# Cosine attention: the steps of the late small network, each one place later in the order of TensorE and ScalarE

### What is the reference?

```python
def _L1_xattn_ref(Q, K, V, ...):          # Q = layernorm(x), K = V = ctx
    Qn, Kn, Vn = layernorm1(Q), layernorm1(K), layernorm1(V)
    q, k, v = split_heads(Qn @ wq), split_heads(Kn @ wk), split_heads(Vn @ wv)
    attn = einsum('bhqd,bhkd->bhqk', l2norm(q), l2norm(k))
    out = einsum('bhqk,bhkd->bhqd', attn, v)
    x = Q + merge_heads(out) @ wo
    h = gelu(layernorm2(x) @ w1 + b1)     # the small network, 128 -> 512 -> 128
    return x + h @ w2 + b2
```

### Which lines change?

On PE, steps 0, 1 and 2 of the small network move one place later within batch 1, and step 3 (the third chunk) moves from the end of batch 1 to batch 2, between the key projection and `attend`. ScalarE's copies move with them: that of step 2 is now its last action in batch 1, behind the square root of the query norms, and that of step 3 comes in batch 2 behind the copy of the keys. Steps 4 and 5, the GELU, and the lists of VectorE, GpSimd and the DMA queue stay.

```diff
 (PE)
                     project(*ahead, "k")
+                if b == 2 and has_prev:
+                    mlp(g.prev(), 3)
                 if b > 0:
                     attend(g, b - 1)
...
                     project(*ahead, "v")
-                if b == 1 and has_prev:
-                    mlp(g.prev(), 0)
                 if b == 2 and has_next:
                     context(g.next())
                 through_wo(g, b, more)
                 if b == 1 and has_prev:
-                    mlp(g.prev(), 1)
+                    mlp(g.prev(), 0)
                 if more:
                     project(*ahead, "q")
                 if b == 1 and has_prev:
-                    mlp(g.prev(), 2)
+                    mlp(g.prev(), 1)
                 if b == 2 and has_next:
                     queries_input(g.next())
                 turn_queries(g, b, more)
                 if b in (1, 3) and has_prev:
-                    mlp(g.prev(), 3 if b == 1 else 5)
+                    mlp(g.prev(), 2 if b == 1 else 5)
 (ScalarE)
                     keys(*ahead)
+                if b == 2 and has_prev:
+                    mlp(g.prev(), 3)
                 key_value(g, b)
                 if more:
                     norms(*ahead, "k")
-                if b in (1, 2) and has_prev:
-                    mlp(g.prev(), 0 if b == 1 else 4)
+                if b == 2 and has_prev:
+                    mlp(g.prev(), 4)
                 if b == 3 and has_prev:
                     gelu(g.prev())
-                if b == 1 and has_prev:
-                    mlp(g.prev(), 1)
                 if b == 2 and has_next:
                     context(g.next())
+                if b == 1 and has_prev:
+                    mlp(g.prev(), 0)
                 if more:
                     squares(*ahead, "q")
                 if b == 1 and has_prev:
-                    mlp(g.prev(), 2)
+                    mlp(g.prev(), 1)
...
                     norms(*ahead, "q")
                 if b == 1 and has_prev:
-                    mlp(g.prev(), 3)
+                    mlp(g.prev(), 2)
```

### Where does the old version spend its time?

How to read it: one execution, slowest core, us unless ns; L and a number is a source line. 1 busy time by engine, 2 the same in 40 slices (tenths; PEclk the granted TensorE clock), 3 DMA queues, 4 the chain that set the end, 5 groups by cost and what they waited for, 6 DMA issues and landing times.

```text
span 2236.2 us, 48345 instructions; the slowest of 8 cores (2214.8 to 2236.2 us)
## 1 busy us (share of the span) xinstructions
PE 1980.3 (89%) x19652; PEld 1459.0 (65%) x19652; DVE 1549.4 (69%) x3905; ACT 1056.8 (47%) x1598; POOL 442.9 (20%) x506
## 2 busy tenths in 40 slices
PE   5999999699999997999999999999973768678699
PEld 3666666577777775777777777777742335455498
DVE  3777776577767766877777777777738768657544
ACT  2555555333333333666666666666641534324321
POOL 2122121000000002222223222223212016213100
PEclk9999999699999998999999999999985876585599
DMA  6000000000000000000000000000000000000100
GB/s 192 9 8 11 8 8 6 23 1 1 1 1 1 1 1 9 6 6 4 4 5 4 4 4 7 4 4 1 2 1 38 0 17 1 19 12 1 38 1 10
DMA packets 15399, 26.71 MB, mean 12 GB/s; under 512 B 4677, under 2 KB 10676, under 8 KB 14668
## 3 DMA queue, kind: packets, MB, share of 16 engines
q1 hardware_dynamic: 14084, 23.27, 3.4%
q10 hardware_dynamic: 1096, 0.37, 0.1%
HBM read 23.10 MB, written 0.52 MB: 11 GB/s over the span
## 4 chain that ended last, share of the span: by engine, by line
PE 47%; DVE 20%; ACT 7%; issue 4%; POOL 1%; DMA 0%; DVEq 0%; SPq 0%; POOLq 0%; ACTq 0%
PE psum L1211 8%; PE psum L1188 3%; PE psum L1189 3%; PE psum L1190 3%; PE psum L1622 3%; DVE sb_arena L1893 3%; PE psum L2338 3%; PE psum L1203 2%; PE psum L789 2%; PE psum L1556 2%; DVE sb_arena L1941 2%; PE psum L1604 2%; PE psum L1558 2%; PE psum L1557 2%; PE psum L2057 2%
## 5 line engine op out<-in xcount | busy, mean ns | idle before, releaser
L1824 POOL TENSOR_TENSOR sb_arena<-sb_arena 128x1024 f32<-128x1024 f32 x64 | 122.5, 1915 | 485.9 <-DVE sb_arena L1900 485.9
L1262 ACT ACTIVATE sb_arena<-psum 128x512 f32<-128x512 f32 x160 | 95.5, 598 | 226.0 <-PE psum L1190 224.2
L229 POOL TENSOR_TENSOR sb_ln_ve<-sb_ln_mom,sb_eps 128x4 f32<-128x4 f32 x72 | 14.4, 200 | 888.3 <-DVE sb_ln_mom L223 888.3
L1893 DVE TENSOR_REDUCE sb_arena<-sb_arena 77x16 f32<-77x1024 f32 (+1 forms) x128 | 154.7, 1208 | 50.6 <-ACT sb_arena L1700 30.9
L1556 PE MATMUL psum<-sb_rounded 128*77 128x512 f32 (+1 forms) x384 | 181.8, 473 | 5.6 <-DVE sb_rounded L1886 3.9
L1211 PE MATMUL psum<-sb_f_down,sb_arena 128*128 128x128 f32 x1280 | 183.5, 287 | 0.0
L1211 PEld LDWEIGHTS psum<-sb_f_down,sb_arena 128*128 128x128 f32 x1280 | 156.6, 192 | 33.3 <-issue 31.9
L1388 DVE TENSOR_TENSOR sb_arena<-sb_arena,psum 128x512 f32<-128x512 f32 x144 | 98.8, 686 | 114.8 <-PE psum L1190 68.1
L527 ACT ACTIVATE sb_arena<-psum 77x1024 f32<-77x1024 f32 x128 | 130.8, 1022 | 92.2 <-PE psum L414 92.2
L1557 PE MATMUL psum<-sb_rounded 128*77 128x512 f32 (+1 forms) x384 | 152.0, 396 | 0.0
L1558 PE MATMUL psum<-sb_rounded 128*77 128x512 f32 (+1 forms) x384 | 151.9, 396 | 0.0
(11 more groups left out here) (293 smaller groups left out, 4615.3 us busy)
## 6 DMA issues: line engine op xcount, KB each, us to landing
sb_arena<-in_ctx_T_dram SPq DMA_DIRECT2D x20, 154.0 KB, 2.4
sb_arena<-in_ctx_tok_dram SPq DMA_DIRECT2D x16, 154.0 KB
sb_x<-in_x_dram SPq DMA_DIRECT2D x2, 1216.0 KB, 19.3
sb_x_wide<-in_f_w_dram SPq DMA_DIRECT2D x1, 2048.0 KB, 8.2
sb_arena<-in_f_w_dram SPq DMA_DIRECT2D x4, 512.0 KB, 6.9
sb_x<-in_x_dram SPq DMA_DIRECT2D x1, 1152.0 KB, 14.5
sb_f_down<-in_f_down_dram SPq DMA_DIRECT2D x1, 576.0 KB
sb_arena<-in_f_gate_dram SPq DMA_DIRECT2D x1, 576.0 KB, 3.5
```

The source lines that it names most:

```text
L1824: pool.tensor_tensor(q, q, f.inv[1].unsqueeze(2).broadcast_to([P, HEADS, f.hd]), ALU.mult).then_inc(s["qn"], 1)
L1893: dve.tensor_reduce(f.ss[j][0:n], f.sq[j][0:n].rearrange("p (h d) -> p h d", h=HEADS), AX, ALU.add).then_inc(s["ss" + e], 1)
```

### How long did it take before?

| | |
|---|---|
| time, median of 3 runs | 2236.25 us (2235.45 to 2238.3) |
| profiled execution | 2237.98 us, span 2236.2 us on core 4 |
| spans of the 8 cores | 2214.8 to 2236.2 us |
| PE busy, whole span | 1980.3 us (89%) |
| VectorE (DVE), ScalarE (ACT), GpSimd (POOL) busy | 1549.4, 1056.8, 442.9 us |
| 945 to 1640 us, inside the stage: PE, DVE, ACT busy | 668.25, 530.77, 450.38 of 695 us |
| PE's granted clock in that stretch | 1.00 |

### What was expected?

The prediction took the loop to be closed by ScalarE and VectorE working in turn, not by PE's order. The 1.4 us saved ends in a new wait; 15 x 1.45 = 22 us more gives 2258 us, 80% range 2248 to 2266.

### Did it help?

The kernel now needs 2.0% more time.

The changed kernel takes 2278.28 us (median), the kernel before 2235.85 us; the ratio is 1.0204, 95% interval 1.0152 to 1.0255. That is 42 us more by the medians, where 22 us were predicted. In some executions of every kernel the cores of one die or of both show a lower granted clock and the time is longer; the ratios leave these out, "undisturbed" means the others, and the profiled execution of the changed kernel (2393.28 us) is a disturbed one, so that it is read here on its core 0 and only up to 1500 us, where the granted clock is 1.00 or, in short dips, 0.50. The undisturbed executions of the changed kernel took 2274.19 to 2299.88 us with a median of 2274.92, which makes the loss 39 us; by the ratio it is 46.

What follows compares the result with a forecast made beforehand.

Steps and rivals of the forecast that it cites:

- the two waits of batch 1: PE in batch 1 waits 1.08 us for VectorE's normalised rows, 0.34 us for ScalarE's copy; later steps hide both, 1.4 us a group.
- a new wait at the third chunk: Batch 2: third chunk waits for ScalarE's copy behind the square root; attention output matmuls start 1.4 to 1.5 us later.
- VectorE's list is not shortened: Batch 1: VectorE works without a gap from the normalised rows to the sum of squares at 1095.74 us, square root at 1096.98.
- TensorE's order is not what closes the loop: Cosine attention stage: PE looks full, but its order does not set the loop of a group, 49.1 us.
- The prediction's way to the other side: VectorE's list ends earlier, the copy is in time, both waits are gained: 15 x 1.4 = 21 us, 2215 us; faster 8%.
- The loop, 49.1 to about 50.6 us: Cosine attention stage: the loop of one group grows by the new wait, 15 x 1.45 = 22 us in sum.
- a term put at nothing: TensorE's clock behind the new wait: the prediction named no cost for it; its sum was 15 x 1.45 = 22 us.

### Why was the prediction right in its direction and the loop, and wrong in the size?

The stage runs in a loop over groups of four batches. The third chunk is one of the steps of the small network, all of which use one PSUM bank, so that each waits until ScalarE has copied the step before out of it; behind it TensorE does the attention output matmuls.

- **That the two waits of batch 1 would go, 1.4 us a group: right.** TensorE waited 1.08 us for the normalised rows and 0.34 us for ScalarE's copy in each group; in the changed kernel the transposes and the first chunk wait for nothing.
- **That their time would be lost again in a new wait at the third chunk: right.** The prediction said that the copy of the second chunk, now behind a square root that waits for VectorE, would hold back the third chunk. In the trace TensorE waits 2.7 us there in every group. With that copy alone put ahead of the square root, and TensorE's order left as changed, the wait is 0.35 us, the loop of a group 48.45 us, and the time 0.9969 of before (interval 0.9954 to 0.9984). So the copy's place behind the square root is what turns a gain of about 7 us into a loss of 42.
- **That VectorE's list is not shortened, so that the copy can't be there in time: right.** VectorE's sum of squares, which the square root waits for, starts 9.9 us after the start of the normalised rows in both kernels: 1095.74 against 1085.83 us before, 1053.55 against 1043.65 after.

```profile
1085.83 2.73 DVE L1941 TENSOR_SCALAR sb_arena<-sb_arena 128x128 f32<-128x128 f32 x4
...
1043.65 2.73 DVE L1943 TENSOR_SCALAR sb_arena<-sb_arena 128x128 f32<-128x128 f32 x4
```

- **That TensorE's order is not what closes the loop: not so in general.** The loop follows the place of the attention output matmuls behind that sum of squares. They start 1.50 us after its start before the change and 3.05 us after it in the changed kernel (1006.03 against 1002.98), with loops of 49.00 and 50.57 us. With the copy ahead of the square root they start 0.71 us after it (1045.67 against 1044.96), and the loop is 48.45 us. So when the copy is in time, 0.55 of the 1.42 us that TensorE no longer waits come back. The prediction's way to the other side, both waits gained whole and 21 us less, priced this too high: the gain is about 7 us.
- **The loop, 49.1 to about 50.6 us, 15 x 1.45 = 22 us: right, a little small.** Where no dip of the clock falls a group takes 50.57 us against 49.00, so 15 x 1.57 = 24 us. The third chunk started 0.05 us after the end of the copy and took 0.96 us from its start to the next matmul, not 0.9.
- **The step that failed is a term put at nothing: TensorE's clock.** The sum took every duration from rows at a granted clock of 1.00 and let the new wait cost only its length. At the end of the 2.7 us wait the granted clock fell to 0.50 (1.2 GHz instead of 2.4) for a few us in 8 of 11 groups, and each of these took 1.4 to 2.9 us more than without the dip. The mean of the 11 loops is 51.84 us; with the wait filled with matmuls whose result nobody reads, it is 50.48, so 15 x 1.36 = 20 us, an estimate. The filled kernel took 2261.49 us against 2278.28 with the wait empty, 17 us less (14 by the medians of the undisturbed executions), with TensorE doing more. Its time is what the prediction forecast for the change itself (2258, range 2248 to 2266).

The main cause, outright: ScalarE's copy of the second chunk was put behind a square root that waits for VectorE. That makes TensorE wait 2.7 us in every group where it waited 1.4 us in all before. Over 15 groups this costs about 24 us by lengthening the loop and 14 to 20 us more by letting TensorE's clock fall to half. The two make 38 to 44 us; 42 were measured by the medians, 39 by those of the undisturbed executions. Why the clock fell in some groups and not in others, behind waits of the same length, was not found out.

The Trainium skill, page "TensorE: Matmul & The Clock Gate", section "What's actually happening", says of the clock that "the default state is throttled, and activity releases the throttle". The runs agree: matmuls without a use keep it at 1.00 (895 to 1500 us of the filled kernel), and the same dependence with TensorE idle does not in 8 of 11 groups.

### What carries over to other kernels?

When steps of a side task move to a later place, look at each engine's list separately: the step itself may be harmless, and the copy that frees its buffer may have come to stand behind an instruction that waits for another engine. Price a new wait of TensorE by what it does to the loop and by what the clock loses behind it. Two short waits (1.08 and 0.34 us a group) left the clock at 1.00 here, and taking them away gave back 0.55 us, not their length. The one of 2.7 us that took their place lengthened the loop by 1.57 us (24 us in all) and cost 14 to 20 us more by the clock. Where an order can't be had without such a gap, work that nobody reads shows how much of the loss is clock, because it leaves the dependences as they are.

### What did the runs show of the hardware that was not expected?

- Waits of 1.08 us in every group (kernel before) left the granted clock at 1.00; a wait of 2.7 us in every group brought it to 0.50 in most groups but not in all. In the two groups shown, waits of 2.70 and 2.69 us were followed by 2.84 and 4.34 us for the same work. Waits of other lengths were not tried.
- A dip shows twice in a trace: in the granted clock, and as stretched instructions (the pair of L1622 at 2.07 instead of 1.12 us, sixteen of L1604 at 2.54 instead of 1.95 us).
- Ten matmuls without a use, each with a result of 77x512, fitted into 2.52 us of the wait and delayed neither ScalarE nor VectorE: the loop was at the same 50.57 us as in groups of the changed kernel without a dip.
